# A state-space layer and a routed FFN on one core: C rows through device memory instead of TensorE's broadcast

**Trace summary.** The page is one execution under the profiler, slowest core; times in us unless marked ns, Lnnn a source line. Parts: engine busy times, 40 slices in busy tenths (PEclk is TensorE's granted clock), DMA queues, the critical chain, the costliest instruction groups (busy, mean ns, idle before and its releaser), DMA issues.

```text
span 311.6 us, 3298 instructions
## 1 busy us (share of the span) xinstructions
PE 276.5 (89%) x982; PEld 145.9 (47%) x984; DVE 186.7 (60%) x293; ACT 142.6 (46%) x232; POOL 180.5 (58%) x152
## 2 busy tenths in 40 slices
PE   8997989877597999997388999999999999999991
PEld 3433323322133454554333565656656656655660
DVE  1549998999999999997897332322322322322420
ACT  1259578999649947575700123223223223223230
POOL 8229985989999979984006045345306546344231
PEclk9999897999989999999679999999999999999999
DMA  6300699100041000100793012322333243213212
GB/s 211 127 0 0 231 374 372 38 0 0 0 144 60 0 0 0 46 24 1 185 380 109 18 35 37 64 36 38 63 138 49 52 69 43 58 35 47 23 20 33
DMA packets 18161, 24.61 MB, mean 79 GB/s; under 512 B 2152, under 2 KB 13168, under 8 KB 18128
## 3 DMA queue, kind: packets, MB, share of 16 engines
q1 hardware_dynamic: 12128, 17.03, 16.3%
q0 software_dynamic: 4416, 6.03, 11.7%
q10 hardware_dynamic: 1600, 1.33, 1.3%
HBM read 19.02 MB, written 6.42 MB: 82 GB/s over the span
## 4 chain that ended last, share of the span: by engine, by line
PE 53%; DVE 15%; POOL 12%; issue 9%; ACT 6%; DMA 2%; POOLq 1%; DVEq 0%; ACTq 0%
PE ps L1136 24%; PE ps L1156 12%; POOL prod L540 5%; PE ps L977 4%; DVE w_all L1345 4%; ACT w_all L723 3%; DVE ps L1336 3%; PE ps L1148 3%; PE ps L879 3%; DMA out<-c_rows,index 2%; PE ps L871 2%; PE ps L1124 2%; DVE ctx_pad L1345 1%; POOL du L460 1%; PE ps L933 1%
## 5 line engine op out<-in xcount | busy, mean ns | idle before, releaser
L1136 PE MATMUL ps<-w_all,c_rows 128*128 (+1 forms) x180 | 84.6, 593 | 1.3 <-DVE c_rows L1533 1.2
L977 PE MATMUL ps<-prod,ident 128*128 128x512 f32 x128 | 63.1, 618 | 2.0 <-POOL prod L540 1.9
L1533 DVE COPY c_rows<-ps 128x256 f32<-128x256 f32 x23 | 9.8, 425 | 87.5 <-PE ps L1124 87.4
L593 POOL DMA_INDIRECT out<-c_rows,index x15 | 23.7, 1579 | 46.6 <-ACT c_rows L848 37.6
L723 ACT ACTIVATE w_all<-delta,neg_a 128x510 f32<-128x510 f32 x64 | 42.4, 710 | 7.5 <-DVE w_all L1345 3.6
L1136 PEld LDWEIGHTS ps<-w_all,c_rows 128*128 128x128 f32 x180 | 32.3, 190 | 24.6 <-issue 23.6
L1156 PE MATMUL ps<-w_all,c_rows 128*128 (+1 forms) x176 | 41.6, 379 | 0.0
L848 ACT ACTIVATE c_rows<-ps,slot_weight 128x256 f32<-128x256 f32 x23 | 10.9, 474 | 66.1 <-PE ps L1156 63.4
L540 POOL TENSOR_TENSOR prod<-w_all,c_rows 128x1024 f32<-128x1024 f32 x16 | 37.6, 2354 | 5.2 <-PE ps L977 3.0
L1336 DVE TENSOR_TENSOR ps<-du,ps 128x1024 f32<-128x1024 f32 x32 | 38.7, 1209 | 0.3 <-POOL du L477 0.3
L571 POOL DMA_INDIRECT xg<-normed_rows,index x23 | 23.1, 1002 | 26.7 <-DVE index L1479 20.0
(11 more groups left out here) (240 smaller groups left out, 361.7 us busy)
## 6 DMA issues: line engine op xcount, KB each, us to landing
w_all<-in_w SPq DMA_DIRECT2D x24, 512.0 KB, 7.7
xs<-in_x ACTq DMA_DIRECT2D x2, 512.0 KB, 7.7
sum_rows<-xs SPq DMA_DIRECT2D x2, 512.0 KB, 5.6
normed_rows<-u SPq DMA_DIRECT2D x2, 512.0 KB, 4.6
u<-in_conv_w_t SPq DMA_DIRECT2D x1, 512.0 KB, 5.5
xg<-normed_rows,index POOLq DMA_INDIRECT x23, 2.8
ctx_pad<-in_ctx_t ACTq DMA_DIRECT2D x1, 256.0 KB, 3.4
ctx_pad<-in_ctx_t SPq DMA_DIRECT2D x1, 256.0 KB, 5.9
```

Source lines behind the costliest of these rows:

```text
L593: pool.indirect_dma_start(out=acc_rows if s < E else out_rows, out_offset=bass.IndirectOffsetOnAxis(ap=index[:, s:s + 1], axis=0), in_=yo[ ...
L977: mm = pe.matmul(ps[:, et], ident[:], prod[:, et, j], start=False, stop=final and j == 1, skip_group_check=True)
L1136: mm = pe.matmul(ps[:, bank + s % 2], xgt[:, s % 2, k * P:(k + 1) * P], weights_of(e, at + k * I, I), start=(k == 0), stop=(k == HK - 1))
```

**Starting point.**

| what | value |
|---|---|
| device time, median of 3 runs | 313.81 us (313.77 to 313.91) |
| the profiled execution: its time, its span | 313.44 us, 311.6 us |
| TensorE matmul busy | 276.5 us (89%) |
| VectorE busy | 186.7 us (60%) |
| ScalarE busy | 142.6 us (46%) |
| GpSimd busy | 180.5 us (58%) |
| mean of one multiply by B rows (L1336), one scan (L1345) | 1209 ns, 2287 ns |
| mean of one product with C rows (L540) | 2354 ns |
| 16 copies of C rows by ScalarE (L732) | 16.3 us, 1016 ns each |
| VectorE busy from 100 to 140 us of the span | 39.6 us |

**Computes.**

```python
z = layernorm(x)
u = silu(causal_conv(in_proj_w @ ctx) + conv_b)          # (b, e, l)
x_dbl = x_proj_w @ u                                      # rows: dt (8), B (16), C (16)
delta = softplus(dt_proj_w @ dt_lo + dt_proj_b)
A = -exp(A_log)
# for each l in turn:
state = state * exp(delta_l * A) + (delta_l * u_l) * B_l  # (b, e, n)
y_l = sum_n state * C_l
# ...
x = x + transpose((y + D * u) * silu(z))
h = layernorm(x)                                          # then a router over 8 experts, top 2
out = x + sum over chosen e of weight * (silu(h @ w1[e]) * (h @ w3[e])) @ w2[e]
```

**Patch.** The projection's C rows are copied out of PSUM into `dt_lo` (by VectorE for the first pair, by ScalarE for the second) and stored once for each pair to a device-memory tensor. SyncE's queue then brings the two rows of each step back to all 128 partitions by one transfer of 512 KB, one buffer ahead of the products; GpSimd waits for that landing. TensorE's selection matmuls for C and ScalarE's copies are gone. The loads of experts 0 to 4, all issued at once before, are issued one after each of the transfers of steps 2 to 6, and that of expert 5 in step 10. ScalarE makes the second decay of steps 1 and 2 in another place, and TensorE's second projection for delta stands ahead of a summing of products.

```diff
--- before.py
+++ after.py
@@ -201,6 +201,7 @@
         yo = slot_b[:, 3].rearrange("p (s c) -> p s c", s=2)
 
         x_rows_all = nc.dram_tensor("normed_rows", (TOKENS + SLOT_ROWS, H), F32).ap()
+        c_all = nc.dram_tensor("c_rows_all", (PAIRS, DS, T), F32).ap()
         acc_rows = nc.dram_tensor("sum_rows", (TOKENS + SLOT_ROWS, H), F32).ap()
 
         s_small = sem("small_landed")
@@ -250,9 +251,10 @@
         s_zt = sem("z_tanh_done")
         s_zs = sem("z_tanh_plus_one")
         s_gz = sem("gated_z_ready")
-        s_rows = sem("c_rows_broadcast")
+        s_csrc = sem("c_rows_copied_out_of_projection")
+        s_cst = [sem(f"c_rows_of_pair_{p}_stored") for p in range(PAIRS)]
         s_brow = sem("b_rows_broadcast")
-        s_crow = sem("c_rows_copied")
+        s_crow = [sem(f"c_rows_of_parity_{par}_landed") for par in range(2)]
         s_decay = sem("decay_ready")
         s_drive = sem("drive_ready")
         s_state = sem("state_ready")
@@ -338,13 +340,39 @@
             sp.wait_ge(s_zrow, 1)
             sp.dma_start(x_rows_all[TOKENS:TOKENS + SLOT_ROWS], xg[:, 0]).then_inc(s_zero, 16)
             sp.dma_start(acc_rows[TOKENS:TOKENS + SLOT_ROWS], xg[:, 0]).then_inc(s_zero, 16)
-            for et in range(ET):
-                sp.wait_ge(s_du[et], 1)
-            for e in range(E - 3):
-                load_expert(e)
-            for et in range(ET):
-                sp.wait_ge(s_du[et], PAIRS)
-            load_expert(E - 3)
+
+            def store_c(p):
+
+                sp.wait_ge(s_csrc, p + 1)
+                sp.dma_start(c_all[p], dt_lo[DS:BCR, p]).then_inc(s_cst[p], 16)
+
+            def load_c(n2):
+
+                at = n2 % N2 * 2
+                rows = c_all[n2 // N2, at:at + 2].rearrange("(o j) t -> o j t", o=1)
+                sp.dma_start(c_rows[:, n2 % 2], rows.to_broadcast((P, 2, T))).then_inc(s_crow[n2 % 2], 16)
+
+            store_c(0)
+            sp.wait_ge(s_cst[0], 16)
+            sp.wait_ge(s_bcp, 4)
+            load_c(0)
+            sp.wait_ge(s_spp, 3)
+            sp.wait_ge(s_spv, 3)
+            sp.wait_ge(s_ln, ET)
+            load_c(1)
+            for n2 in range(2, PAIRS * N2):
+                sp.wait_ge(s_prod, ET * (n2 - 1))
+                if n2 == N2:
+                    sp.wait_ge(s_cst[1], 16)
+                load_c(n2)
+                if n2 == 2:
+                    store_c(1)
+                if n2 < 2 + E - 3:
+                    load_expert(n2 - 2)
+                if n2 == N2 + 2:
+                    for et in range(ET):
+                        sp.wait_ge(s_du[et], PAIRS)
+                    load_expert(E - 3)
             for g in range(TG):
                 sp.wait_ge(s_x1, 2 * (g + 1))
                 sp.dma_start(opened_rows[:, g * TT:(g + 1) * TT], xs[:, g * TT:(g + 1) * TT]).then_inc(s_acci[g], 16)
@@ -534,7 +562,7 @@
                         for et in range(ET):
                             n = ET * n2 + et
                             pool.wait_ge(s_state, n + 1)
-                            pool.wait_ge(s_crow, n2 + 1)
+                            pool.wait_ge(s_crow[par], 16 * (n2 // 2 + 1))
                             if n2:
                                 pool.wait_ge(s_sum, n - (ET - 1))
                             pool.tensor_tensor(prod[:, et], states[par][et], c_rows[:, par], ALU.mult).then_inc(s_prod, 1)
@@ -723,21 +751,17 @@
                                 act.activation(decay[:, et, j, :, 1:], delta[:, p * ET + et, :, 1:], ACT.Exp,
                                                scale=neg_a_q[:, et, i, 2 * par + j:2 * par + j + 1]).then_inc(s_decay, 1)
 
-                        def copy_c():
-                            act.wait_ge(s_rows, n2 + 1)
-                            if n2 == 1:
-                                act.wait_ge(s_spp, 3)
-                            if n2 >= 2:
-                                act.wait_ge(s_prod, ET * n2 - ET)
-                            act.activation(c_rows[:, par], ps[:, 6:8], ACT.Copy).then_inc(s_crow, 1)
-
                         decay_of(0)
+                        if n2 == 1:
+                            round_bc(1)
+                            decay_of(1)
+                            act.wait_ge(s_left, 2)
+                            act.activation(dt_lo[0:BCR, 1], ps[0:BCR, x_proj_bank[1]], ACT.Copy).then_inc(s_csrc, 1)
                         if n2 == 0:
                             conv_half(2)
                             conv_half(3)
-                        if n2 == 1:
-                            round_bc(1)
                         if n2 == 2:
+                            decay_of(1)
                             for et in range(ET):
                                 softplus_abs(1, et)
                                 softplus_max(1, et)
@@ -754,11 +778,7 @@
                         if n2 == N2 + 6:
                             act.wait_ge(s_lg, 1)
                             act.activation(raw_logits[:].rearrange("p t e -> p (t e)"), ps[:, 6, 0:TT * E], ACT.Copy).then_inc(s_lgc, 1)
-                        if n2 in (1, 2) or n2 >= N2 + 3:
-                            decay_of(1)
-                            copy_c()
-                        else:
-                            copy_c()
+                        if n2 not in (1, 2):
                             decay_of(1)
                         if n2 == 0:
                             tanh_of_half(2)
@@ -933,18 +953,10 @@
                     mm = pe.matmul(ps[:, 2 + 2 * et + j], row_of(0, i, par, j), bc[0:DT0, p], start=True, stop=True)
                 mm.then_inc(s_brow, 1)
 
-            def broadcast_c(p, i, par):
-
-                for j in range(2):
-                    mm = pe.matmul(ps[:, 6 + j], row_of(DS, i, par, j), bc[0:DT0, p], start=True, stop=True)
-                mm.then_inc(s_rows, 1)
-
             pe.wait_ge(s_selm, 1)
             pe.wait_ge(s_bcp, 4)
             broadcast_b(0, 0, 0, 0)
             convolution(3, range(1, TAPS))
-            pe.wait_ge(s_wgc, HK)
-            broadcast_c(0, 0, 0)
             def add_skip(p, opens):
 
                 for et in range(ET):
@@ -1024,32 +1036,32 @@
                                 pe.wait_ge(s_bcr, 1)
                             broadcast_b(*following, 0)
                             if n2 == 0:
-                                pe.wait_ge(s_crow, 1)
+                                pe.wait_ge(s_csrc, 1)
                                 x_proj_halves_of_second_pair()
                             elif n2 == 1:
                                 pe.wait_ge(s_dtlo, 2)
-                                pe.wait_ge(s_bca, 2)
+                                pe.wait_ge(s_csrc, 2)
                                 pe.wait_ge(s_left, 2)
-                                broadcast_c(p, i, 1)
+                                pe.wait_ge(s_wgc, HK)
+                                dt_proj(1)
                                 sum_products(0, 1)
-                            elif n2 == 2:
-                                pe.wait_ge(s_abs, 2 * ET)
-                                pe.wait_ge(s_max1, ET)
-                                broadcast_c(p, i, 0)
-                                sum_products(1, 0)
                             else:
-                                pe.wait_ge(s_crow, n2 + 1)
-                                if n2 in (N2 + 2, N2 + 6):
-                                    turn_x((n2 - N2 - 2) // 4)
+                                if n2 == N2 + 2:
+                                    pe.wait_ge(s_abs, 2 * ET)
+                                    pe.wait_ge(s_max1, ET)
+                                    turn_x(0)
                                 elif n2 == N2 + 3:
                                     pe.wait_ge(s_xtc, HK)
                                     logits_of_x(0, 6, True)
                                 elif n2 == N2 + 4:
+                                    pe.wait_ge(s_lgc, 1)
                                     turn_y(0)
                                 elif n2 == N2 + 5:
+                                    pe.wait_ge(s_ytc, 1)
                                     logits_of_y(0, 6, True)
-                                else:
-                                    broadcast_c(*following)
+                                elif n2 == N2 + 6:
+                                    pe.wait_ge(s_lgc, 2)
+                                    turn_x(1)
                                 if n2 == N2 + 1:
                                     pe.wait_ge(s_u, PAIRS * ET)
                                     pe.wait_ge(s_yc, 1)
@@ -1062,28 +1074,9 @@
                             broadcast_b(*following, 1)
                             if n2 == 0:
                                 x_proj_products_of_second_pair()
-                            elif n2 == 1:
-                                pe.wait_ge(s_crow, 2)
-                                dt_proj(1)
-                            elif n2 == 2:
```

(18 more changed lines are left out.)

**After the run.** The kernel now needs 0.58% less time.

| | before | changed |
|---|---|---|
| median of 17 runs each | 313.92 us (313.23 to 314.85) | 312.26 us (310.69 to 313.70) |
| profiled execution: time, span | 313.44 us, 311.6 us | 312.64 us, 310.8 us |
| TensorE / ScalarE busy | 276.5 / 142.6 us | 272.4 / 128.7 us |
| granted clock, mean of the span | 0.965 | 0.955 |

The ratio is 0.9942 (95% interval 0.9925 to 0.9958): the changed kernel is 0.6% faster; the medians lie 1.7 us apart. Its runs spread over 3.0 us, those of the kernel before over 1.6 us.

A forecast was written before the change was run, and what follows sets the result against it. The prediction took VectorE's state loop as the bound: 1.1 us from the longest wait plus 1.0 us from short waits, 2.1 us saved, everything behind moving up unchanged, gives 311.8 us, range 310.9 to 313.8 (faster by over 0.2%: 0.72).

The forecast's parts named there:

- VectorE's loop sets the pace, and its waits are the whole prize: State loop, 28.7 to 142.2 us: VectorE sets the pace and waits only about 2.8 us over the whole stretch.
- A copy less on ScalarE removes the short waits, for it has no idle time in those steps: Short waits before scans, 1.0 and 0.4 us, end with a decay; one ScalarE copy less saves 1.0 of 1.4 us.
- The long wait goes because the decay now stands ahead of softplus: VectorE's longest wait, 1.14 us, for the decay pair starting at 47.84 us; moving it ahead of softplus saves 1.1 us.
- TensorE, idler, falls to the lower clock and VectorE waits: Most early loop steps: TensorE's 5 us becomes 8 and more, VectorE waits about 1 us in several; about 316 us; slower 0.14.
- the predicted sum of 2.1 us: State loop, VectorE's waits for decays: 1.1 us from the longest and 1.0 of 1.4 us from the short ones saved.
- The transfer hides: State loop: the new 512 KB transfer, like one landing in 5.5 us, is needed about 8 us after issue, so costs nothing.

**Why the time came out inside the range, and which steps of the prediction were wrong.**

**Main cause.** The kernel became faster because ScalarE's decays are no longer late, and they were late because it had stood still behind TensorE. ScalarE works through its list in order. Before, it waited 3.6 us between 41 and 53 us, 2.3 us for TensorE's C matmuls and 1.3 us for the second delta projection, which in TensorE's list stood behind a sum of products and B rows. TensorE in turn waited 0.45 us for ScalarE's softplus pieces ahead of C matmuls at 48.12 us. From 53 to 76 us ScalarE then worked 22.78 of 23 us and could not catch up, and VectorE, the engine that sets the pace, waited 2.5 us before scans. The change takes the C matmuls out of TensorE's list and the copies out of ScalarE's, and moves the projection ahead of the sum: ScalarE waits in that stretch only for VectorE, and those 2.5 us are gone. A new wait of 1.16 us for B rows took a part back, and the medians lie 1.7 us apart.

What shows it are kernels in which TensorE's idle time in step 1 was filled with six matmuls whose results are not used. That kernel took 310.84 us. With the copies' load put back on ScalarE, but without the waits for TensorE, it took 310.94 us, and VectorE had no wait before a scan. With copies and C matmuls put back together with their waits for each other it took 315.81 us, and 2.6 us of waits before scans were back. With the C matmuls of steps 3 to 9 alone it took 310.85 us; those of steps 1 and 2, for which ScalarE had waited, were not tried alone, nor were both loads without the waits. So the waits for TensorE, added to the copies' work, made ScalarE late. Not shown is that the waits had to go: the changed kernel takes away the copies' work too, and either might have been enough.

**"VectorE's loop sets the pace, and its waits are the whole prize": right.** The scans' waits fell from 2.5 us to none, a new one of 1.16 us came, and the last scan ended 1.21 us earlier. With the new wait healed the time is 310.84 us, about 3.1 us (ratio 0.9901) below the kernel before.

**"A copy less on ScalarE removes the short waits, for it has no idle time in those steps": the waits went, the reason was incomplete.** Three of VectorE's four short waits before scans lie between 53 and 76 us, where ScalarE indeed had no idle time. What the prediction left out are the 3.6 us of waits for TensorE before 53 us, which made it late; one look at ScalarE's own waits would have shown them. Sixteen copies of 1.0 us cost nothing once they waited for no matmul: from 41 to 76 us ScalarE then worked 34.61 of 35 us, and VectorE did not wait before a scan.

**"The long wait goes because the decay now stands ahead of softplus": wrong.** The new place alone, in the kernel before, gave 313.52 us (ratio 0.9983, interval 0.9965 to 1.0001) and moved a 1.13 us wait from 49 to 59 us. The old place in the changed kernel with the idle time filled gave 310.78 us, the same as the new place. Moving one item in the list of the late ScalarE moved the place where its lateness showed.

**"TensorE, idler, falls to the lower clock and VectorE waits": named as the way to slower, and it happened once.** TensorE was idle for 1.34 us before the second delta projection. In the next stretch, from 44 to 46 us, its granted clock was 0.51, about the lower of its two levels (1.2 and 2.4 GHz), and the sum of products took 3.50 us instead of 1.98. The change had also put projection and sum ahead of the B rows, so these came at 47.00 us and VectorE waited 1.16 us. Six matmuls of no use in that idle time kept the clock at 1.00 and brought 1.4 us. The old order, the sum and the B rows ahead of the projection, brought as much (310.91 us); there the clock stayed at 1.00 although TensorE had stood still for 1.56 us, so the idle time did not lower it each time. This loss was missing from the predicted sum of 2.1 us. The Trainium skill (TensorE: Matmul & The Clock Gate, section "What's actually happening") says that half rate is the gate's default and that recent activity releases it; the trace agrees, with 0.51 after the idle time and 1.00 when it was filled.

The lower clock also came from 80 to 90 us, with 0.66 in the changed kernel against 0.83, and cost VectorE nothing there: it was busy 9.90 of 10 us in both. Here a longer sum cost time only where the next B rows stood behind it without slack.

**"The transfer hides": right.** Each transfer of C rows landed in 4.0 us (median) against the 5.5 us assumed, and GpSimd waited for none. The Trainium skill (DMA: Bandwidth & Descriptors, section "Rules for kernel authors") advises to issue a transfer early and to wait on its semaphore late; the trace agrees, with no wait on a transfer in the list of GpSimd's waits. By the formula of the same page of the Trainium skill for another issuing path (section "Anatomy of one DMA — SWDGE (gpsimd) path"), 2.0 us and 512 KB at 436 GB/s would make an estimate of 3.2 us; the measured 4.0 us decides.

**The sum.** Predicted were 2.1 us saved and 311.8 us; measured 1.7 us between the medians and 312.26 us. That the number is so near is partly luck, as two misses offset each other: the waits for decays were wholly removed, 2.5 us instead of 2.1, and 1.16 us were given back in the profiled execution to B rows that came late.

**What stays open.** The changed kernel's 17 runs spread from 310.69 to 313.70 us, those with the idle time filled from 310.75 to 310.97 us (four runs; up to 311.42 us with loads put back beside it), and the five with the old order from 310.54 to 311.69 us. The changed kernel's four shortest, 310.69 to 311.14 us, lie where the filled kernel's do, so the clock may not have fallen in step 1 in them. Only one execution was profiled, so that is inferred. In that execution TensorE's warm-keeping matmuls ahead of the first expert slot also ran at a clock of 0.58 (163 to 166 us), and the lead over the kernel before, 1.57 us at the slot indices, had shrunk to 0.88 us at the first expert matmul (168.40 against 169.28 us). In the filled kernel the clock was 1.00 there and the lead 2.87 us at both places. So the changed kernel's profile also lost about 0.7 us behind the loop; no run isolates this.

Why the kernel with both loads and their waits came out slower than the kernel before (315.81 against 313.84 us) is known in part. In its profiled execution, at 314.27 us, VectorE waited 0.9 us more for B rows, since sum and B rows stood behind TensorE's wait for a copy; the 1.5 us between that execution and the median were not profiled. The idle time was not filled in the kernel before, whose clock fell to 0.50 from 48 to 50 us.

**What to carry to other kernels.**

When the pacing engine waits for a helper, read the helper's own waits some microseconds earlier before counting its work: an in-order engine that is 99% busy can be in time, and one that is 89% busy can be late, if it stands still at a handover. Count a handover that a change takes out of two in-order lists beside the work that it takes out of either. When the change leaves TensorE with a gap, look at what stands behind the gap in its list: fill the gap, or put the result that the pacing engine needs ahead of long work.

**What the runs showed of the hardware beyond what was expected.**

In the changed kernel's profile 1.34 us of idle time before 41.83 us was followed by a granted clock of 0.51 from 44 to 46 us and 0.64 from 46 to 48 us; with six cheap matmuls in the gap the clock was 1.00 in both stretches, and with the old order too, behind 1.56 us of idle time. A transfer of 512 KB that repeats two rows of 2 KB to 128 partitions landed in 4.0 us (median of 16), while experts' weights went through the same queue and the core's transfers reached 380 GB/s in all; VectorE's multiply and scan (1210 and 2287 ns) were not longer for it than before (1209 and 2287 ns).
